# Local attention: order of VectorE's cosine products, shifted copies and residual

**Profile.** One profiled execution on the slowest core, in us unless ns is written; L12 is line 12 of the kernel. 1 busy time (PEld: TensorE's weight loads), 2 busy tenths in 40 slices (PEclk: granted clock), 3 DMA queues, 4 the chain that ended last, 5 costly groups with the idle time before them and its releaser, 6 DMA issues. The chain is left out here.

```text
span 2190.4 us, 44750 instructions
## 1 busy us (share of the span) xinstructions
PE 1638.2 (75%) x11768; PEld 1212.6 (55%) x11768; DVE 1709.4 (78%) x4420; ACT 1397.8 (64%) x4344; POOL 1183.9 (54%) x1560
## 2 busy tenths in 40 slices
PE   3888888854888888896888888793956666666466
PEld 2666666631556566583566656583635455454355
DVE  4887777766888888645888888656779999999744
ACT  2998788873666677643667767635865555555445
POOL 1665566633666666103666666100078999999500
PEclk9999999986999999997999999897988989989878
DMA  5000000000000000000000000000043434434101
GB/s 155 14 2 1 1 1 1 1 1 0 1 1 0 0 0 1 1 0 0 2 0 0 0 0 1 1 0 1 8 165 144 141 147 153 149 139 153 39 11 39
DMA packets 28876, 80.90 MB, mean 37 GB/s; under 512 B 6868, under 2 KB 19264, under 8 KB 20416
## 3 DMA queue, kind: packets, MB, share of 16 engines
q1 hardware_dynamic: 28736, 79.44, 10.2%
HBM read 76.81 MB, written 2.62 MB: 36 GB/s over the span
## 5 line engine op out<-in xcount | busy, mean ns | idle before, releaser
L1571 PE MATMUL ps<-Y,ident 128*128 128x256 f32 x1024 | 283.6, 433 | 173.3 <-POOL Y L1455 97.1
L760 POOL TENSOR_SCALAR w_probs<-w_probs,w_sum 128x192 f32<-128x192 f32 (+1 forms) x512 | 252.3, 512 | 220.2 <-DVE w_sum L895 220.2
L1571 PEld LDWEIGHTS ps<-Y,ident 128*128 128x128 f32 x1024 | 214.3, 217 | 239.1 <-POOL Y L1455 109.9
L1497 ACT ACTIVATE ps<-m_dt,m_A 128x255 f32 (+1 forms) x512 | 213.3, 462 | 204.5 <-DVE ps L1528 136.8
L442 POOL TENSOR_SCALAR a_probs<-a_probs,a_sum 128x256 f32<-128x256 f32 x512 | 242.1, 492 | 169.5 <-DVE a_sum L544 169.5
L1449 POOL TENSOR_TENSOR Y<-m_bcb,m_du 128x1024 f32<-128x1024 f32 x128 | 300.7, 2366 | 25.7 <-PE ps L1571 24.9
L811 ACT ACTIVATE w_probs<-w_scores,w_min 128x192 f32<-128x192 f32 (+1 forms) x512 | 212.2, 417 | 147.8 <-DVE w_min L889 146.8
L483 ACT ACTIVATE a_probs<-a_scores,a_min 128x256 f32<-128x256 f32 x512 | 253.7, 502 | 19.0 <-DVE a_min L538 19.0
L750 POOL TENSOR_TENSOR w_rs<-w_qk,w_xpos 128x256 f32<-128x256 f32 x256 | 234.8, 949 | 43.9 <-DVE w_qk L864 41.9
L933 PE MATMUL ps<-w_qkv,w_hT 128*128 128x512 f32 x384 | 199.8, 658 | 74.6 <-DVE Y L908 63.7
L538 DVE CUSTOM_DVE_ANT_0 a_scores<-ps,a_dist 128x256 f32<-128x256 f32 x512 | 186.5, 420 | 58.7 <-PE ps L622 32.7
(11 more groups left out here) (181 smaller groups left out, 3894.9 us busy)
## 6 DMA issues: line engine op xcount, KB each, us to landing
m_bcb<-m_bc_rows SPq DMA_DIRECT2D x64, 1024.0 KB, 4.7
X<-in_x SPq DMA_DIRECT2D x4, 512.0 KB, 6.6
out_x<-X SPq DMA_DIRECT2D x8, 256.0 KB, 2.3
w_qkv<-in_wqkv SPq DMA_DIRECT2D x2, 768.0 KB, 4.6
a_copies_in<-in_copies SPq DMA_DIRECT2D x1, 1024.0 KB, 6.5
g_w<-in_w SPq DMA_DIRECT2D x2, 341.0 KB
a_rope<-in_rope SPq DMA_DIRECT2D x1, 512.0 KB, 4.0
w_wo<-in_wo SPq DMA_DIRECT2D x2, 256.0 KB, 4.9
```

What stands on the lines that cost most here:

```text
L760: e.tensor_scalar(pr, pr, SM[:, m, s, j:j + 1], 1.0, ALU.mult, ALU.mult).then_inc(S["n_ready"], 1)
L1497: e.activation(decay(k)[:, n * SEQ + 1:(n + 1) * SEQ], DT[:, ch, bass.ds(i, 1), 1:SEQ].rearrange("p a s -> p (a s)"), ACT.Exp, scale=A[:, ...
L1571: ins = e.matmul(ps[:, ABANK + m, ch * SEQ:(ch + 1) * SEQ], ident[:, :], HB[:, k % NH, n, :], start=(k == 0 and n == 0), stop=(k == NPC - ...
```

**Timings so far.**

- time, median of 3: 2197.35 us
- the profiled execution's own time: 2192.14 us
- its span in the trace: 2190.4 us
- VectorE (DVE) busy: 1709.4 us, 78%
- TensorE matmul (PE) busy: 1638.2 us, 75%
- ScalarE (ACT) busy: 1397.8 us, 64%
- GpSimd (POOL) busy: 1183.9 us, 54%
- from 640 to 800 us, local attention of the first layer: DVE, PE, ACT, POOL busy: 140.44, 137.31, 113.26, 108.67 us
- granted TensorE clock in that stretch: 1.00

**Computes.**

```python
h = shift_token(x)                       # second half of the features comes from the token before
q, k, v = jnp.split(h @ wqkv, 3, axis=-1)
q = l2norm(q) * qs
k = l2norm(k) * ksc
q = q * cos * scale + rotate_half(q) * sin * scale
k = k * cos / scale + rotate_half(k) * sin / scale
o = local_attention(q, k, v)             # softmax over this and the previous window of 64
x = x + o @ wo
```

**Patch.** The cosine products of q and k become two calls. VectorE's order in s = 1 becomes lengths, invert, move, norm, cosines of q, shift, residual, evac; in s = 0 it becomes invert, move, cosines of k, rotate, evac. The shifted copies and the residual, now called at 0 and 4, are those of the same tiles as before, at the end of s = 1 instead of the start of the next s = 0. No instruction is added or removed.

```diff
@@ -866,13 +866,12 @@
                                                 RN[:, m % 2, n * FH:(n + 1) * FH].unsqueeze(2).to_broadcast([P, FH, FD]), ALU.mult)\
                                  .then_inc(S["qk_ready"], 1)
 
-                        def cosines(T, m):
-                            for n in range(2):
-                                e.wait_ge(S["qk_ready"], 2 * T + n + 1)
-                                e.tensor_tensor(RC[:, n * INNER:(n + 1) * INNER].rearrange("p (h c) -> p h c", c=FD),
-                                                QK[:, n * INNER:(n + 1) * INNER].rearrange("p (h c) -> p h c", c=FD),
-                                                xpos[:, m % TPB, 2 * n, :].unsqueeze(1).to_broadcast([P, FH, FD]), ALU.mult)\
-                                 .then_inc(S["rc_ready"], 1)
+                        def cosines(T, m, n):
+                            e.wait_ge(S["qk_ready"], 2 * T + n + 1)
+                            e.tensor_tensor(RC[:, n * INNER:(n + 1) * INNER].rearrange("p (h c) -> p h c", c=FD),
+                                            QK[:, n * INNER:(n + 1) * INNER].rearrange("p (h c) -> p h c", c=FD),
+                                            xpos[:, m % TPB, 2 * n, :].unsqueeze(1).to_broadcast([P, FH, FD]), ALU.mult)\
+                             .then_inc(S["rc_ready"], 1)
 
                         def rotate(T, m):
                             e.wait_ge(S["rc_ready"], 2 * T + 2)
@@ -908,15 +907,16 @@
                                 e.tensor_tensor(flat(Y[:, r, :]), ps[:, QBANK, 0:P], flat(Y[:, r, :]), ALU.add).then_inc(S["y_ready"], 1)
 
                         def step(pair, prep):
-                            prep(1, shift)
-                            pair(5, residual)
                             prep(2, lengths)
                             pair(1, invert)
                             pair(0, move)
                             prep(2, norm)
+                            prep(2, lambda T, m: cosines(T, m, 0))
+                            prep(0, shift)
+                            pair(4, residual)
+                            prep(3, lambda T, m: cosines(T, m, 1))
                             prep(3, rotate)
                             pair(2, evac)
-                            prep(2, cosines)
                         run(e, step)
 
                     @block.tensor
```

**Estimate beforehand.** The prediction took the mutual waiting of VectorE and TensorE once per tile as the bound. About 0.95 us for each of 64 tiles, 60 us, gave 2197.35 - 60 = 2137 us, between 2116 and 2170 us.

**After the run.** New time over old: 0.9665, so faster.

The changed kernel took 2120.12 us, the median of 4 runs (2115.32 to 2121.75), against 2196.23 us for the kernel before (median of 4). The medians differ by 76 us. The ratio is 0.9665, with a 95% interval of 0.9629 to 0.97, which is 66 to 81 us less. In the profiled executions the span fell from 2190.4 to 2113.5 us, by 76.9 us.

The account below looks back on a forecast made before the run.

Parts of the forecast that it names:

- The loop: Per tile, VectorE's residual releases TensorE's projection, whose following transposes release VectorE's eviction: 63.7 and 67.6 us idle, one loop.
- The projection follows the scores without a wait: Residual ending about 1.5 us earlier, near 715.9 us, lets TensorE project after scores at 716.2; transposes come 1.2 us earlier.
- The delayed eviction has slack: VectorE's 0.41 us eviction can go behind the residual, since its reader on TensorE comes next step, after the projections.
- The sum: Over both layers the gain is at most 63.7 us by TensorE and 67.6 by VectorE; 60 us was taken.
- Shorter products: VectorE's product of k, away from GpSimd's sines, may fall below its mean of 1136 ns; nothing was counted.
- The way to the other side: The residual waits for the output projection, holding VectorE's eviction and moves: 1.2 us per tile, about 2210 us; slower chance 0.05.

**Why the prediction was right, and where its sum was short.**

The main cause of the gain is that VectorE's shifted copies and residual come earlier, so that TensorE no longer waits for them before it projects q and k. TensorE's idle time there fell from 74.6 to 3.9 us, which is 70.7 of the 76.9 us by which the span of the profiled executions fell; another 3.8 us is the projection's own busy time (199.8 to 196.0 us). Four runs bear on it:

- Moving only the shifted copies and the residual between the two products took 63 us off (ratio 0.9711, interval 0.9694 to 0.9727), while VectorE's products stayed long (136.7 us against 140.5).
- Moving only the product of k, which takes it out from in front of them, took off 68 us (0.9697, 0.9674 to 0.972).
- With k moved and a second product of q put in front of them, the gain was gone (0.999, 0.9974 to 1.0006) and TensorE's wait was 74.7 us again. VectorE also had 68.1 us more work there, so this run alone does not separate the wait from the work.
- With k moved but the copies and the residual behind the moves, VectorE was busy 27 us less than in the kernel before, TensorE waited 135.5 us, and the kernel took 164 us more (1.0738, 1.0691 to 1.0786).

**The loop.** The prediction said that TensorE's wait for the residual and VectorE's wait for the probability transposes are two sides of one loop, and not two gains to be added. Right: both waits nearly went, by 70.7 and 62.9 us, and the time fell by 76 us, not by 134.

**The projection follows the scores without a wait.** The prediction had the residual end about 1.5 us earlier and the transposes come 1.2 us earlier. Right: in the kernel after, the projection starts at 715.80 us, behind scores that start at 715.16, and the residual has ended at 715.36. In the same tile of the kernel before, the norm is this row:

```profile
712.64 1.28 DVE L864 TENSOR_TENSOR w_qk<-ps,w_rn 128x512 f32<-128x512 f32 x2
```

Counted from the start of the norm (712.64 us before, 712.35 after), the residual ends 1.7 us earlier, the projection starts 1.3 us earlier, and VectorE's eviction of the transposes 1.4 us earlier.

**The delayed eviction has slack.** The prediction let the eviction of the transposed probabilities go behind the residual at no cost. Right but for a little: TensorE's waits for it, none before, are 2.6 us at the weighted sums and 1.4 us at the next transposes, in the kernel after:

```profile
L990 PE MATMUL ps<-w_probsT,w_v 128*64 128x128 f32 x1536 | 112.1, 281 | 2.6 <-DVE w_probsT L900 2.6
...
L976 PE MATMUL ps<-ident,w_probs 128*128 128x128 f32 x768 | 105.2, 273 | 1.4 <-DVE w_probsT L900 1.4
```

**The sum.** The range, 2116 to 2170 us, held the time, but the forecast of 60 us (2137 us) was 16 to 17 us short of the measured 76. The step that failed is "the sum is 63.7 us at most by TensorE". 63.7 us is only the part of the wait whose last releaser was the residual. The same row, here of the kernel before with all its releasers, has 74.6 us in all:

```profile
L933 PE MATMUL ps<-w_qkv,w_hT 128*128 128x512 f32 x384 | 199.8, 658 | 74.6 <-DVE Y L908 63.7 <-DVE w_hT L851 10.9
```

10.9 us were released by the shifted copies, which the change moves as well, and 7.0 of these went too. The measured gain is above both of the prediction's caps, 63.7 us by TensorE and 67.6 us by VectorE, and only the width of the range held it. The forecast then took a further discount, to 60, for new small waits. They exist (the residual waits for the output projection 33.1 us in all, 14.7 before), but fall mostly on VectorE, while TensorE goes on.

**Shorter products.** The prediction said that the product of k may fall below 1136 ns and counted nothing. The mean of both fell to 829 ns, 34.4 us of VectorE's time in all, and the following sum of the rotated halves took 79.3 us against 85.8. VectorE's own account closes at 76.6 of the 76.9 us of span: 62.9 us less idle before the eviction, 34.4 and 6.5 us less work, 5.0 us less idle before the lengths, against 17.1 us more idle before the residual and 15.1 us more at the moves, the reciprocals and the rotation (6.9, 2.0 and 6.2). This freed time is not worthless: adding 49.5 us of products back, behind the shifted copies, cost 34 us. Yet it is not the cause: with the products long and only the order changed 63 us came, and the full change is ahead of that by 0.0046 (10 us), with intervals that overlap. Most of these 10 us are again TensorE's wait before the projection, which is 12.9 us with the order alone and 3.9 us in the full change. Three things differ between the two kernels: the product of q ahead of the residual is shorter (0.84 against 1.20 us in a tile of each), the eviction now stands behind the residual and not ahead of it, and the moves start earlier. No run told their shares apart.

**The way to the other side.** The prediction named the residual's wait for the output projection, at 1.2 us per tile, and a time of 2210 us. Over 64 tiles 1.2 us are 77 us, so that 2210 takes some 64 us off again for "what is saved elsewhere", a term that was not worked out. The wait came, but at 18.4 us more over 64 tiles, 0.3 us each, while TensorE goes on with the scores.

**What to carry to other kernels.**

When two engines wait for each other once per round, look for the small operation that lets the other engine start, and put it ahead of the long ones that nobody awaits; then count the whole idle time before the released instruction, whichever operation released it last. A test that changes the order alone tells such a wait from a gain in work. Moving the releasing operation late can be dearer than its wait where the waiting engine is TensorE, since the granted clock may fall as well: here it did, and 94 of the 164 us lost were slower projections.

**What the runs showed of the hardware.**

A VectorE product with two SBUF inputs is longer beside a GpSimd instruction that reads two SBUF tensors. Beside GpSimd's sines, the 128x512 product took 1.20 us (the median from 640 to 800 us of the kernel before); behind the moves, beside GpSimd's divisions, it took 0.69 to 0.87 us in the changed kernel. GpSimd pays in turn: in the changed kernel four divisions took 3.02 us beside product and rotation, 1.63 us beside VectorE's moves and norm, whose first input lies in PSUM. The Trainium skill says in "SBUF — State Buffer", section "SBUF: two separate sides", that a VectorE instruction with two SBUF inputs and a GpSimd instruction that reads SBUF take turns at one pair of ports, each for its whole length. The longer product and the longer divisions above agree with that. Directly behind the norm, with the sines already started, the product of q took 0.84 us, so that the moment at which it starts seems to matter; no run tested this alone.

A pause of TensorE of 1.2 us per tile in the kernel before (716.20 to 717.40 us) left the granted clock at 1.00, the 2.4 GHz level. In the kernel with the product of k moved and the copies and residual behind the moves, a pause was 2.04 us. The granted clock was 0.65 on average over the projections behind it, so that part of them ran at the 1.2 GHz level, and over the whole kernel a projection's matmul took 925 ns in the mean against 658. Of the 164 us that this kernel lost against the kernel before, 60.9 us are longer waits before the projection (135.5 against 74.6) and 94.0 us are slower projections (293.8 against 199.8). The Trainium skill's "TensorE: Matmul & The Clock Gate", section "Part 1: The HAM clock gate (the "warmup" mystery)", has the clock at half rate or full rate by how busy TensorE has been. The granted clock of 0.65 behind the pause and of 1.00 ahead of it agrees with that, and so does the mean from 640 to 800 us, 0.87 in this kernel against 1.00 in the kernel before.
